# Three instruction orders of a two-block network redrawn, with two bank choices and the first router's softmax moved

### Which function is being tuned?

```python
def L0_ffn(x):                      # tokens (8, 576, 64); F = 128, 8 experts, the pick is per IMAGE
    logits = mean(x, axis=1) @ Wr + br
    rw = softmax(logits)
    scale = where(rw.sum(0) * S > capacity, capacity / (rw.sum(0) * S), 1.0)
    top_w, top_i = top_k(softmax(rw * scale), 2); top_w = softmax(top_w)
    out = sum_k top_w[k] * (gelu(x @ W1[top_i[k]] + b1) @ W2[top_i[k]] + b2)
    return layer_norm(out + x, gamma, beta)

def L1_ffn(x):                      # H = 256, 8 experts, the pick is per TOKEN
    top_w, top_i = top_k(x @ Wg + bg, 2); top_w = softmax(top_w)
    return sum_e w_dense[:, e] * (gelu(x @ W1[e] + b1[e]) @ W2[e] + b2[e])

x = x + L0_conv(ln_channels(x))     # 1x1 to 32 channels, products of all channel pairs, 1x1, 1x1
t = tokens(x); t = t + L0_ffn(ln(t)); x = image(t)
x = x + conv3x3(ln_channels(x)) / 9
t = tokens(x); t = t + L1_ffn(ln(t)); x = image(t)
```

### What does the change do?

- TensorE's order: the fillers around the first router and the normalisations 2 and 3 are other in number and place, `down0 3 1` comes ahead of `root 3 0`, `root 2 1` ahead of `spread 3 0`, `center 3 3` and `center 3 4` come earlier by a step or two, `root 3 1` stands ahead of the spreads of normalisation 4, and fewer mixture steps stand ahead of `turn_all`.
- The second group's gates are turned by one `turn_all 1` after 8 mixture steps, where three `turn` stood after 10, 16 and 20.
- ScalarE: `moments` can be given as `square` and `copy` apart, and some chunks of normalisations 3 and 4 are; `gate 0 2` is where it was, `gate 1 2` stands after 3 + 7 + 10 mixture steps instead of 3 + 9 + 13.
- VectorE: `down0 3 1` ahead of `root 3 0`; the second group's gate runs in one piece.
- VectorE in the first router: the difference for the second softmax comes ahead of the first selection of weights, and the selections are cut into single ones.
- Banks: chunk 2 of normalisation 3 gets bank 6, the sums of batch 1 of normalisation 1 bank 6, the logits of group 0 bank 5, the turned gates banks 6 and 7. Waits are moved accordingly: `hidden` 1 no longer waits for the second router's first step, the first `down` does.

```diff
--- before.py
+++ after.py
@@ -131,7 +131,7 @@
 LN_BANK = [[6, 7, 5, 0, 1, 6], [7, 6, 7, 6, 7, 5]]
 BATCHES = [[[0], [1, 2], [3, 4, 5]], [[0, 1, 2], [3, 4], [5]]] + [[[0, 1, 2], [3, 4, 5]]] * 3
 ROWS_AT = [0, 3, 6, 6, 6]
-SUMS_BANK = [[6, 7, 0], [7, 7, 5]]
+SUMS_BANK = [[6, 7, 0], [7, 6, 5]]
 AMP_BANK = [2, 3]
 Y_BANK = [4, 0]
 FC_BANK = [5, 1]
@@ -139,8 +139,8 @@
 TURNED_BANK = [5, 7]
 GROUP_BANK = [0, 6]
 CONV_PAIR = [1, 2, 3, 3]
-LOGIT_BANK = [1, 6]
-TURN_BANK = [7, 6, 7]
+LOGIT_BANK = [5, 6]
+TURN_BANK = [6, 7]
 
 
 def batch_of(i, c):
@@ -166,6 +166,8 @@
 
 
 def ln_bank(i, c):
+    if (i, c) == (3, 2):
+        return GROUP_BANK[1]
     return LN_BANK[i][c] if i < 2 else GROUP_BANK[c // GCH] + (c % GCH + i) % 2
 
 
@@ -186,13 +188,13 @@
...
-        root 1 1, root 1 2, warm 2, spread 1 3, spread 1 4, unread 3, spread 1 5, warm 2, route_logits, warm 2, route_loads, warm 2, route_picks, warm 5,
-        hidden0 0, unread 2, weights, unread 4, hidden0 2, bias, down0 0 0, down0 0 1, hidden0 4, hidden0 6, down0 1 0, hidden0 8, down0 1 1, hidden0 10, root 2 0, down0 2 0, hidden0 12, down0 2 1, spread 2 0, spread 2 1, hidden0 14, spread 2 2,
-        center 3 0, center 3 1, center 3 2, down0 3 0, root 3 0, down0 3 1, unread 2, spread 3 0, spread 3 1, unread 2, spread 3 2, root 2 1, conv 0,
-        spread 2 3, spread 2 4, conv 1, center 4 0, spread 2 5, center 4 1, center 4 2, center 3 3, root 4 0, center 3 4, center 3 5, unread 1,
-        spread 4 0, spread 4 1, root 3 1, spread 4 2, logits 0 0, logits 0 1, mix 1, logits 0 2, mix 7, turn_all, mix 2, spread 3 3, spread 3 4, mix 1,
-        spread 3 5, mix 1, conv 2, mix 4, conv 3, mix 4, center 4 3, center 4 4, mix 2, center 4 5, mix 4, root 4 1, mix 6, spread 4 3, spread 4 4,
-        mix 4, spread 4 5, mix 2, logits 1 0, logits 1 1, logits 1 2, mix 10, turn 1 0, mix 6, turn 1 1, mix 4, turn 1 2, mix 102,
+        root 1 1, root 1 2, warm 2, spread 1 3, spread 1 4, unread 3, spread 1 5, warm 2, route_logits, warm 2, route_loads, warm 2, route_picks, warm 4,
+        hidden0 0, weights, unread 5, hidden0 2, bias, down0 0 0, down0 0 1, hidden0 4, hidden0 6, down0 1 0, hidden0 8, down0 1 1, hidden0 10, root 2 0, down0 2 0, hidden0 12, down0 2 1, spread 2 0, spread 2 1, hidden0 14, spread 2 2,
+        center 3 0, center 3 1, center 3 2, down0 3 0, down0 3 1, root 3 0, unread 3, root 2 1, spread 3 0, spread 3 1, spread 3 2, conv 0,
+        spread 2 3, spread 2 4, conv 1, center 4 0, spread 2 5, center 3 3, center 4 1, center 4 2, center 3 4, root 4 0, center 3 5, unread 3, root 3 1,
+        spread 4 0, spread 4 1, logits 0 0, spread 4 2, logits 0 1, mix 1, logits 0 2, mix 6, turn_all 0, mix 1, spread 3 3, spread 3 4, mix 1,
+        spread 3 5, mix 1, conv 2, mix 2, conv 3, mix 4, center 4 3, center 4 4, mix 2, center 4 5, mix 4, root 4 1, mix 6, spread 4 3, spread 4 4,
+        mix 4, spread 4 5, mix 2, logits 1 0, logits 1 1, logits 1 2, mix 8, turn_all 1, mix 118,
     """,
     "ACT": """
...
@@ -200,9 +202,9 @@
...
-        moments 3 0, moments 3 1, moments 3 2, root 3 0, moments 2 3, moments 2 4, moments 2 5, root 2 1, moments 4 0, moments 4 1, moments 4 2,
-        moments 3 3, root 4 0, moments 3 4, moments 3 5, root 3 1, table 1, mix 3, gate 0 2, mix 9, moments 4 3, moments 4 4, moments 4 5, mix 13,
-        gate 1 2, mix 55,
+        moments 3 0, square 3 1, square 3 2, copy 3 1, copy 3 2, moments 2 3, root 3 0, moments 2 4, moments 2 5, root 2 1, moments 4 0, square 3 3,
+        moments 4 1, square 4 2, copy 4 2, copy 3 3, root 4 0, moments 3 4, moments 3 5, root 3 1, table 1, mix 3, gate 0 2, mix 7, moments 4 3, moments 4 4,
+        moments 4 5, mix 10, gate 1 2, mix 60,
     """,
     "DVE": """
...
@@ -211,10 +213,10 @@
...
-        spread 1 3, spread 1 4, spread 1 5, router, down0 0 1, down0 1 1, root 2 0, spread 2 0, spread 2 1, spread 2 2, down0 2 1, root 3 0, down0 3 1, spread 3 0, spread 3 1, spread 3 2, root 2 1, conv 0, spread 2 3,
-        spread 2 4, conv 1, spread 2 5, root 4 0, spread 4 0, spread 4 1, spread 4 2, root 3 1, gate 0 0, gate 0 1, gate 0 2, gate 0 3, turn_all,
-        spread 3 3, spread 3 4, spread 3 5, mix 1, conv 2, conv 3, mix 2, root 4 1, spread 4 3, spread 4 4, mix 1, spread 4 5, gate 1 0, gate 1 1, mix 1,
-        gate 1 2, gate 1 3, mix 1, turn 1 0, mix 1, turn 1 1, turn 1 2, mix 13,
+        spread 1 3, spread 1 4, spread 1 5, router, down0 0 1, down0 1 1, root 2 0, spread 2 0, spread 2 1, spread 2 2, down0 2 1, down0 3 1, root 3 0, spread 3 0, spread 3 1, spread 3 2, root 2 1, conv 0, spread 2 3,
+        spread 2 4, conv 1, spread 2 5, root 4 0, spread 4 0, spread 4 1, spread 4 2, root 3 1, gate 0 0, gate 0 1, gate 0 2, gate 0 3, turn_all 0,
+        spread 3 3, spread 3 4, spread 3 5, conv 2, mix 1, conv 3, mix 1, root 4 1, mix 1, spread 4 3, spread 4 4, spread 4 5, mix 1, gate 1 0, gate 1 1,
+        gate 1 2, gate 1 3, mix 1, turn_all 1, mix 15,
     """,
 }
 
@@ -496,7 +498,9 @@
                             pe.wait_ge(x3_done, PAIRS)
                     if k < 2 and i > 2:
                         pe.wait_ge(LN[i - 1]["normed"], GCH * g + k + 2)
-                    if k == 2:
+                    if (i, c) == (3, 2):
+                        pe.wait_ge(f0_act, 4 * PAIRS)
+                    elif k == 2:
                         pe.wait_ge(LN[i]["squared"], c - 1)
                         pe.wait_ge(LN[i]["copied"], c - 1)
                 pe.matmul(psum(ln_bank(i, c)), E("center"), X[:, chunk(c)], start=True, stop=True).then_inc(LN[i]["centered"], 1)
@@ -545,6 +549,8 @@
                 pe.wait_ge(LN[i]["inverted"], b + 1)
                 if i != 2:
                     pe.wait_ge(LN[i]["copied"], cs[-1] + 1)
+                if (i, c) == (2, GCH):
+                    pe.wait_ge(LN[3]["normed"], GCH)
                 if i == 3 and c >= GCH:
                     pe.wait_ge(gT_done, 3)
                 k = same_bank(i, c)
@@ -735,33 +741,24 @@
 
                 pe.wait_ge(late_ld, 16)
                 pe.wait_ge(x3_done, PAIRS // GROUPS * (g + 1))
-                pe.wait_ge(LN[4]["normed"], GCH * (g + 1) if g else max(2, k + 1))
+                pe.wait_ge(LN[4]["normed"], GCH * (g + 1) if g else k + 1)
                 for t in tiles(GCH * g + k):
                     n = 2 * (t - GTILES * g)
                     mm = pe.matmul(PS[:, LOGIT_BANK[g], EXP * n:EXP * (n + 2)], N[:, t * TILE:(t + 1) * TILE], L("wg"), start=True, stop=True)
                 if k == GCH - 1:
                     mm.then_inc(lg_mm, 1)
 
-            def turn_all():
-
-                pe.wait_ge(gt, GT_ALL)
-                pe.wait_ge(LN[3]["copied"], NCH)
+            def turn_all(g):
+
+                pe.wait_ge(gt, GT_ALL * (g + 1))
+                if g == 0:
+                    pe.wait_ge(LN[3]["copied"], NCH)
+                else:
+                    pe.wait_ge(LN[4]["normed"], NCH)
                 for t in range(GTILES):
-                    mm = pe.matmul(PS[32 * (t % 3):32 * (t % 3) + 32, GROUP_BANK[1], t // 3 * TILE:(t // 3 + 1) * TILE],
+                    mm = pe.matmul(PS[32 * (t % 3):32 * (t % 3) + 32, TURN_BANK[g], t // 3 * TILE:(t // 3 + 1) * TILE],
                                    gw_flat[:, 2 * EXP * t:2 * EXP * (t + 2)], E("ident"), start=True, stop=True, skip_group_check=True)
                 mm.then_inc(gT_mm, 3)
-
-            def turn(g, q):
-
-                pe.wait_ge(gt, GT_ALL * (g + 1))
-                if q == 2:
-                    pe.wait_ge(gT_done, 3 * g + 1)
-                for k in range(3):
-                    t = 3 * q + k
-                    mm = pe.matmul(PS[32 * k:32 * k + 32, TURN_BANK[q], 0:TILE], gw_flat[:, 2 * EXP * t:2 * EXP * (t + 2)], E("ident"),
-                                   start=True, stop=True, skip_group_check=True)
-                mm.then_inc(gT_mm, 1)
-
 
             def hidden(q, g, b):
                 n = (TEAMS * q + g) * BLOCKS + b
@@ -771,7 +768,6 @@
                 if n < RING:
                     pe.wait_ge(x3_done, PAIRS // GROUPS)
                     if n == 1:
-                        pe.wait_ge(gt, GT_LOGITS)
                         pe.wait_ge(LN[4]["normed"], GCH)
                 else:
                     pe.wait_ge(f1_act, n - RING + 1)
@@ -794,6 +790,7 @@
                         pe.wait_ge(o_mul, TEAM * (last[-1] + 1))
                     elif m == 0:
                         pe.wait_ge(x3_done, PAIRS // GROUPS)
+                        pe.wait_ge(gt, GT_LOGITS)
                     else:
                         pe.wait_ge(gT_done, 3 * GROUPS)
                         pe.wait_ge(LN[4]["normed"], NCH)
@@ -808,7 +805,7 @@
             part = {"center": center, "root": root_, "spread": spread, "amplify": amplify, "l1": l1, "turned": turned,
                     "products": products, "spread_l1": spread_l1, "fc": fc, "route_logits": route_logits, "route_loads": route_loads,
```

(49 more changed lines are left out.)

### What does the profiler show before the change?

The page is one execution under the profiler, slowest core; times in us unless marked ns, Lnnn a source line. Parts: engine busy times, 40 slices in busy tenths (PEclk is TensorE's granted clock), DMA queues, the critical chain, the costliest instruction groups (busy, mean ns, idle before and its releaser), DMA issues.

```text
span 302.3 us, 6447 instructions
## 1 busy us (share of the span) xinstructions
PE 278.1 (92%) x2472; PEld 141.5 (47%) x2472; DVE 157.1 (52%) x359; ACT 142.0 (47%) x225; POOL 33.3 (11%) x74
## 2 busy tenths in 40 slices
PE   6899999998888977999998999997989999999994
PEld 4464453365654535556444633352324444444572
DVE  3576877786642464275733354746443073334544
ACT  3542334335257573016542245445255566655672
POOL 5124545200046000000000000000000000000000
PEclk9999999999999998699799999999999999999999
DMA  7616868650000000000006990000005994530010
GB/s 201 249 46 179 221 190 250 166 219 0 2 0 1 2 1 2 2 0 2 0 10 159 212 189 1 3 0 2 0 7 116 223 205 92 106 70 2 0 37 21
DMA packets 11566, 24.09 MB, mean 80 GB/s; under 512 B 2192, under 2 KB 4400, under 8 KB 11408
## 3 DMA queue, kind: packets, MB, share of 16 engines
q1 hardware_dynamic: 9808, 19.19, 25.8%
q0 software_dynamic: 1328, 3.84, 5.0%
q10 hardware_dynamic: 400, 0.66, 0.8%
HBM read 14.73 MB, written 1.33 MB: 53 GB/s over the span
## 4 chain that ended last, share of the span: by engine, by line
PE 74%; DVE 11%; ACT 5%; issue 4%; DMA 4%; DVEq 1%; SPq 0%; ACTq 0%; POOLq 0%
PE PS L804 20%; PE PS L782 19%; PE PS L602 5%; PE PS L727 5%; PE PS L502 4%; PE PS L554 3%; PE PS L534 3%; PE PS L619 2%; DMA moved<-gates_hbm 2%; PE PS L591 2%; PE PS L567 2%; PE PS L682 2%; DVE roots L1032 2%; PE PS L700 1%; PE PS L626 1%
## 5 line engine op out<-in xcount | busy, mean ns | idle before, releaser
L782 PE MATMUL PS<-N,late 64*64 64x512 f32 (+1 forms) x640 | 72.3, 560 | 0.6 <-DVE yraw L1233 0.6
L934 ACT ACTIVATE h<-PS,late 128x1024 f32<-128x1024 f32 (+1 forms) x40 | 39.2, 1025 | 35.6 <-PE PS L782 35.6
L934 ACT ACTIVATE amp<-PS,late 128x1024 f32<-128x1024 f32 (+1 forms) x40 | 39.2, 1026 | 34.9 <-PE PS L782 34.9
L782 PEld LDWEIGHTS PS<-N,late 64*64 64x64 f32 x640 | 26.2, 135 | 34.5 <-issue 33.5
L804 PE MATMUL PS<-h,late 64*64 64x512 f32 (+1 forms) x320 | 35.2, 550 | 2.5 <-DVE D L1293 1.3
L804 PE MATMUL PS<-amp,late 64*64 64x512 f32 (+1 forms) x320 | 35.0, 548 | 0.0
L1293 DVE SCALAR_TENSOR_TENSOR D<-PS,late,moved 128x512 f32<-128x512 f32 (+1 forms) x24 | 14.8, 657 | 34.3 <-PE PS L804 20.9
L1293 DVE SCALAR_TENSOR_TENSOR D<-PS,late,gB_odd 128x512 f32<-128x512 f32 x16 | 11.3, 746 | 29.4 <-PE PS L804 29.4
L1299 DVE TENSOR_TENSOR X<-D,X 128x512 f32<-128x512 f32 (+1 forms) x40 | 25.3, 633 | 2.1
L502 PE MATMUL PS<-X,early 128*128 128x384 f32 x48 | 20.7, 547 | 3.3 <-DMA X<-x_in 1.4
L405 POOL DMA_DIRECT2D moved<-amp x40 | 19.7, 497 | 27.9 <-DMA moved<-amp 12.8
(11 more groups left out here) (154 smaller groups left out, 297.3 us busy)
## 6 DMA issues: line engine op xcount, KB each, us to landing
gB_odd<-gates_hbm SPq DMA_DIRECT2D x4, 1024.0 KB, 17.7
moved<-amp SPq DMA_DIRECT2D x40, 96.0 KB, 3.3
moved<-amp POOLq DMA_DIRECT2D x35, 96.0 KB, 3.0
moved<-gates_hbm SPq DMA_DIRECT2D x4, 512.0 KB, 7.3
moved<-gates_hbm SPq DMA_DIRECT2D x2, 1024.0 KB, 9.6
late<-late_in SPq DMA_DIRECT2D x1, 1852.0 KB, 7.6
moved<-gates_hbm SPq DMA_DIRECT2D x4, 256.0 KB, 5.6
mix<-mix_in SPq DMA_DIRECT2D x1, 897.0 KB, 9.3
```

The source lines that it names most:

```text
L782: mm = pe.matmul(PS[64 * r:64 * r + 64, 2 * ring(n) + half, 0:w], L("w1")[rows, u:u + 64], N[rows, a:a + w], start=True, stop=True, skip_g ...
L934: act.activation(h2[n // 2 % 2][:, 2 * (n % 2):2 * (n % 2) + 2, 0:w], pair(ring(n), w), ACT.Gelu, bias=L("b1")[:, BLOCKS * g + b:BLOCKS * ...
```

### How long did it take before?

| what | before |
|---|---|
| time, median of 3 runs (lowest to highest) | 304.59 us (300.51 to 310.18) |
| the profiled execution: its own time | 304.22 us |
| the profiled execution: span of the trace | 302.3 us |
| TensorE (PE) busy | 278.1 us, 92% of the span |
| TensorE weight loads (PEld, they overlap PE) | 141.5 us, 47% |
| VectorE (DVE) busy | 157.1 us, 52% |
| ScalarE (ACT) busy | 142.0 us, 47% |
| GpSimd (POOL) busy | 33.3 us, 11% |
| share of TensorE in the chain that ended last | 74% |
| share of VectorE, of ScalarE, of DMA in it | 11%, 5%, 4% |
| mean granted TensorE clock | 0.983 of full speed |

### What did the forecast say?

TensorE, busy for 92% of the span, was taken to set the pace. Terms of 1.5 + 2.3 + 1 + 1.5 = 6.3 us, less 0.8 us for new smaller waits, led to 299 us, range 294 to 304.

### Did it help?

The kernel now needs 3.8% less time.

The kernel after takes 288.81 us (median of 10 runs, 288.22 to 292.85), beside 303.08 us for the kernel before (10 runs, 298.67 to 310.18). Runs over 1.5% above the fastest of the same kernel are counted as slow, and every ratio in this document compares the means of the other runs alone: here five of before (mean 300.84 us) and nine of after (mean 289.41 us), which lie 11.4 us apart, where the medians of all ten lie 14.3 us apart. The ratio is 0.962 with a 95% interval of 0.9565 to 0.9676, a gain of 3.8%. The forecast was 299 us within 294 to 304: the direction was right, the gain it counted, 5.5 us, was half of what came.

What follows compares the result with a forecast made beforehand.

Steps and rivals of the forecast that it cites:

- the router: First router: with the softmax put first, its second softmax's difference comes about 2 us sooner; 1.5 us counted after ScalarE's table load.
- the normalisations: Second and third normalisations: another bank removes a 1.3 us wait, issuing the residual earlier saves about 1 us; together 2.3 us.
- the gates: Second gate: TensorE waits 2.1 us for its last step; done in one piece, 1 us counted, as fewer mixture steps cover it.
- the clock: Two 10 us stretches of low granted clock: less idle time may keep it up; 1.5 us counted of 4.6.
- The deduction of 0.8 us for new small waits: Whole kernel: 0.8 us taken off the summed gains for smaller waits that the new order makes.
- The large one that the forecast feared: Undivided second gate keeps VectorE from emptying the mixture's accumulators, costing 3 us; with clock fall, 310 us; slower by over 2%: 0.05.

### Why was the prediction right in direction and half too small?

**What the gain is.** The kernel gained 11.4 us (300.84 to 289.41 us, ratio 0.962, 0.9565 to 0.9676). The main cause is that TensorE no longer waits, and most of it at the gates of the second mixture: about 6.7 us lie behind the first of the second router's logits at equal clock, 4.6 of them behind the second group's. With only the second group's gates put back to the old order, that last stretch took 101.49 us against 97.01. The first router gives 1.65 us, the end of normalisation 2 with the start of 3 gives 2.5, and normalisation 1's other bank 0.43 by the two traces, which was not run alone. The forecast added 1.5 us for the router, 2.3 for the normalisations, 1 for the gates and 1.5 for the clock, and took off 0.8. The two steps that failed are those on the gates: one counted 1 us where 4.6 came, and the other was not in the sum.

**Direction: right.** The forecast said that TensorE bounds the kernel and only its idle time, fillers and clock can be won. VectorE's and ScalarE's busy time did not move (157.1 and 156.8 us, 142.0 and 142.3 us), TensorE's idle time fell from 24.2 to 14.8 us. Still, it held a change within 2% for likelier (0.55) than a gain over 2% (0.40).

**The starting point.** The 299 us are 304.59 less 5.5, and 304.59 was the median of three runs that spread from 300.51 to 310.18. The five runs of before that the ratio counts have a mean of 300.84. So about 4 of the 10 us between 299 and the measured 288.81 come from the starting point, and the rest from the gain that was counted too small.

**The router, counted 1.5 us: right in size, for another reason.** The forecast expected the difference 2 us sooner and took off half a microsecond for ScalarE's table load. With the two weight selections put back ahead of the second softmax's difference, the way from the router's first matmul to the second group of hidden matmuls took 10.51 us as before, and 8.85 without. That is 1.66 us. ScalarE's timeline of the kernel after, then TensorE's:

```profile
81.63 0.18 ACT L889 ACTIVATION_READ_ACCUMULATOR r<-r 8x1 f32 x1
81.84 1.28 ACT L819 ACT_TABLE_LOAD   x1
83.13 0.20 ACT L819 ACTIVATE unread<-eps 128x1 f32<-128x1 f32 x1
83.24 0.19 ACT L892 ACTIVATE r<-r 8x1 f32<-8x1 f32 x1
...
85.53 0.72 ACT L923 ACTIVATE amp<-PS,w2b1sel 128x576 f32<-128x576 f32 x1
```

```profile
85.56 1.38 PE L514 MATMUL PS<-fill 128*128 128x128 f32 x10
86.87 1.24 PE L688 MATMUL PS<-N,w1sel 64*128 64x288 f32 x8
```

The tanh follows the load at once, so the load does hold it back: counted from the router's first matmul (78.53 before, 78.02 after) the tanh comes only 1.25 us sooner (85.00 before, 83.24 now). But the first GELU, for which the second group of hidden matmuls waited 0.71 us before, comes 2.02 us sooner (88.06 before, 85.53 now), because ScalarE's selection now starts 0.16 us behind the start of the tanh and not 0.93. What keeps the gain at 1.65 us is TensorE itself: the GELU is done at 86.25 us, but the ten filler matmuls run until 86.94, and the hidden matmuls start behind them at 86.87 without a wait. So the size was right partly by luck. With fewer fillers some 0.4 us more might be had (an estimate from the 2.02 and 1.65 us); that was not run. The Trainium skill, "ScalarE: Activation LUTs", section "What ACT_TABLE_LOAD costs", gives about 1.28 us for the load, and the trace agrees (1.28). The page adds a drain of about 1.38 us to each switch; here the load starts 0.03 us after the read of the accumulator ends and the next activation 0.01 us after the load, so in this place no such drain is to be seen.

**Normalisations 2 and 3, counted 2.3 us: right.** With the old bank and the old order put back there, waits of 1.27 and 1.80 us came back and the way to the first convolution took 12.00 us against 9.46, 2.54 us. The bank's part of it is the 1.27; some 1.3 us are left for the residual step ahead of the reciprocal and the fillers, where 1 was counted. The two were not run apart.

**The second group's gate, counted 1 us: the step that failed.** The forecast took TensorE's wait of 2.1 us for the gate's last step from the list of waits and halved it, "because fewer mixture steps cover it". Measured were 4.6 us between the two kernels, and 4.48 us with the old order of this part put back alone. Two things were missed.

First, the gate itself became shorter by more than the cover did: the time from the start of the logits until TensorE reaches the turn fell by 2.10 us (11.24 to 9.14), that until the gate is done by 4.69 us. VectorE's timeline of the kernel before:

```profile
202.93 0.31 DVE L1244 SCALAR_TENSOR_TENSOR yraw<-yraw 128x144 f32<-128x144 f32 x1
204.69 1.41 DVE L1293 SCALAR_TENSOR_TENSOR D<-PS,late,gB_odd 128x512 f32<-128x512 f32 x2 [1.45 <-PE PS L804]
...
207.41 0.29 DVE L1249 TENSOR_REDUCE gmx<-yraw 128x18 f32<-128x144 f32 x1
...
210.52 0.39 DVE L1260 TENSOR_SCALAR apart<-apart 128x18 f32<-128x18 f32 x2 [1.23 <-ACT apart L923]
...
211.62 0.31 DVE L1263 TENSOR_TENSOR yraw<-yraw 128x144 f32<-128x144 f32 x1
```

and of the kernel after:

```profile
191.56 0.31 DVE L1252 SCALAR_TENSOR_TENSOR yraw<-yraw 128x144 f32<-128x144 f32 x1
191.90 0.30 DVE L1257 TENSOR_REDUCE gmx<-yraw 128x18 f32<-128x144 f32 x1
...
194.92 0.31 DVE L1271 TENSOR_TENSOR yraw<-yraw 128x144 f32<-128x144 f32 x1
```

Before, a mixture step stood in the middle of the gate: 1.45 us of waiting for it, 2.7 us of its own work (204.69 to 207.41), and then 1.23 us for ScalarE's tanh, which stood behind GELUs. Between the same two rows 4.48 us pass before (202.93 to 207.41) and 0.34 after. Counted from the start of the logits, the gate was done after 13.26 us before the change (211.93 less 198.67) and after 8.57 us with it (195.23 less 186.66). The turn, 9.14 us behind the logits' start (195.80 less 186.66), finds it done.

Second, TensorE had another wait of 1.14 us in this stretch, at a down step and put down to ScalarE, which is not in the sum. By code and trace it belongs to VectorE's copies of the three small turns: with the early gate but the three turns kept it ended at 213.46 us, 0.10 us after the last copy (212.88 plus 0.48), while ScalarE's GELUs had been done since 209.79. With one turn it is gone. In that run the turn's wait of 2.1 us vanished, that of 1.14 us stayed, and the stretch was still 2.27 us longer than after. So of the 4.5 us some 2.2 are the late gate and 2.3 the turning in three; 1.1 us of the latter, beyond the wait, are the turns' own matmuls and smaller gaps.

**The first group's gates, not counted: at least 2.1 us.** The forecast had no term for them. The waits of 0.6 us at the second hidden step and of 1.3 us at a down step stood in the trace of the kernel before. TensorE's timeline of the kernel before, then of the kernel after:

```profile
154.60 0.85 PE L750 MATMUL PS<-early,yraw 128*32 128x128 f32 x18
...
160.49 4.55 PE L727 MATMUL PS<-img,late 64*64 64x288 f32 x72
166.30 1.95 PE L804 MATMUL PS<-h,late 64*64 64x512 f32 x16 [1.26 <-DVE D L1293]
```

```profile
146.84 0.85 PE L759 MATMUL PS<-early,yraw 128*32 128x128 f32 x18
...
151.88 4.56 PE L733 MATMUL PS<-img,late 64*64 64x288 f32 x72
156.24 1.91 PE L778 MATMUL PS<-N,late 64*64 64x512 f32 x16
158.03 4.60 PE L733 MATMUL PS<-img,late 64*64 64x288 f32 x72
162.42 1.93 PE L801 MATMUL PS<-h,late 64*64 64x512 f32 x16
```

VectorE's first product of the kernel before, then of the kernel after:

```profile
164.75 1.41 DVE L1293 SCALAR_TENSOR_TENSOR D<-PS,late,moved 128x512 f32<-128x512 f32 x2 [4.50 <-DMA moved<-gates_hbm]
```

```profile
158.11 1.41 DVE L1295 SCALAR_TENSOR_TENSOR D<-PS,late,moved 128x512 f32<-128x512 f32 x2 [0.23 <-DMA moved<-gates_hbm]
```

The gates' way over DRAM did not become shorter: this product starts 10.15 us after the turn in the kernel before (164.75 less 154.60) and 11.27 us after it now (158.11 less 146.84). But two convolutions with only two mixture steps between them now stand in that way, ahead of the down step that needs the product. With the old order of this part put back, waits of 0.60 and 1.50 us came back, the way from the first group's logits to the second's was 3.4 us longer, and that up to these logits 0.47 us. That is more than the 2.1 us by which the two kernels differ there; part of it is a wait of 0.52 us that neither of them has, and the share of this part is not known more closely.

**The clock, counted 1.5 us: not shown.** The forecast expected less idle time to keep the clock up, and that is not what the trace shows. In the kernel after the granted clock is 0.50, the 1.2 GHz level, from about 137 to 143 us; in the kernel before it was 0.50 from about 119 to 125 and low again at 146 to 149. In the kernel after TensorE was busy for 19.49 of the 20 us from 117 to 137 us, with no wait over 0.40 us, and the clock fell all the same. The loss up to the last matmul is 3.4 us there and 5.1 us before. With the old waits ahead of the convolution put back, the convolution ran at full clock in the execution that was profiled, and the kernel before with only its second group's gates changed had the low clock at 118 to 125 us and then none until the last matmul. The same program varies too: among the executions of the kernel after the mean clock was 0.998 in some (spans of 286.4 to 287.3 us) and 0.980 to 0.988 in others (289.1 to 291.0 us). The Trainium skill, "TensorE: Matmul & The Clock Gate", section "What's actually happening", says that the clock has two levels only, and that the number of matmuls at the lower one at the start of a kernel varies from run to run. The traces agree on the levels (stretches of 1 us wholly at one of them show 0.50 or 1.00); the variation is seen here in the mean clock. So no run puts the 1.7 us between the profiled executions down to a part of the change. Nor is it shown that the clock gained nothing: the 15 executions of the kernel before whose clock is listed had 0.963 to 0.994, and 6 of 12 of the kernel after had 0.998. But the kernel before with only its second group's gates changed reached 0.998 once too, the kernel after did not run beside the others, and the cause stays open.

**The deduction of 0.8 us for new small waits: right in kind.** TensorE has three that before did not have, of 0.34, 0.17 and 0.56 us, 1.1 us in all, and none over 0.6. They lie at the router and ahead of the convolution, so the 1.65 and 2.5 us measured there have them taken off already. The large one that the forecast feared, VectorE unable to empty the accumulators during an undivided gate, is real: on the kernel before, with the second group's gates alone changed, TensorE waited 2.03 us for it and the stretch gained 2.20 us instead of 4.6. By the traces the change avoids it by putting the logits 4 mixture steps earlier, so that the fifth team's down steps end when the gate does: the gate is done at 195.23 us, and the team's product starts at 196.11.

### What carries over to other kernels?

When one engine is busy for over nine tenths of the span, add up all its listed waits, the small ones too and those in stretches that the change only reorders; here four waits of 2.1, 1.1, 0.6 and 1.3 us that had been discounted or left out were almost half of it. A wait at the end of a chain on a second engine is to be followed back through that engine's own order: foreign work placed in the middle of the chain costs its wait, its work and whatever stands behind it on a third engine. A long chain in one piece is free only where no buffer comes due meanwhile, so its place relative to the buffers' hand-over has to be chosen with it. And a forecast needs a starting point: three runs that spread over 10 us put it 4 us off here.

### What was not expected of the hardware?

- The low clock comes in amounts that repeat: summed over stretches of 1 us until the last matmul, the loss was 1.71, 3.41 or 5.12 us (within 0.01) in the profiled executions of all eight kernels. What it cost in time was not always as much (between the two groups' logits of the kernel before it was 0.82 us for a loss of 1.71). Where it fell was not set by the waits that were put back: at 119 to 125 us in before, at 137 to 144 us in the kernel with the old waits ahead of the convolution. Nor did it need a long wait: in the kernel after the longest in the 20 us ahead of it was 0.40 us.
- Distances between fixed steps on TensorE repeat far better than times: the stretch from the second group of hidden matmuls to `center 3 0` was 20.10 to 20.12 us in all eight kernels, while the times of one kernel scattered by 2 to 5 us, and those of the kernel before by 7 to 12.
- The releaser that the profile names can be the wrong one of several semaphores: the step put down to ScalarE started 3.67 us after ScalarE's last GELU for it and 0.10 us after VectorE's copy ended.
